# Tile stage of an adaLN mixture-of-experts kernel: another order of loads and steps, gain rows spread by TensorE, four PSUM banks, six products of zeros at the start

### What is the reference?

```python
x                                   # (4, 256, 512): 1024 rows in 4 batches
mod = (silu(c) @ wmod).reshape(4, 6, 1, 512)
sa, ca, ga, sb, cb, gb = (mod[:, i] for i in range(6))
ga = (2 * (ga >= 0) - 1) * maximum(abs(ga), 0.25)     # gb likewise
attn = (w1 @ w2.T) * sparse_mask                       # 512 x 512
h = layernorm(x) * (1 + ca) + sa
x = x + ga * gelu(h @ attn.T + b2)
h = layernorm(x) * (1 + cb) + sb
logits = h @ gate_w.T                                  # 32 experts, top 2, softmax
x = x + gb * sum over the two experts e of w_e * (h @ expert_w[e].T + expert_b[e])
```

### Which lines change?

The four parts of the mask are loaded ahead of the units of `wmod`, unit 4 ahead of the second pair of x. The first batch's GA, SB and CB are no longer broadcast through HBM: TensorE spreads them over 128 partitions into `ps_m` (`spread`) and ScalarE copies them to `bc`; the other three batches still go through HBM. GA is bounded on VectorE. The first pair's `modulate` is shared between ScalarE and VectorE, and `attention(0)` begins with the high parts. `b2_rows` and `b2_pick` have 128 partitions instead of 64, and their product comes first from tile 1 on. The second transposes and the logits go round four PSUM banks (`row_bank`) and four buffers of `g` instead of two. The calls of all engines are reordered, a first GELU is placed ahead on ScalarE, and TensorE does six products of zeros before its first real one.

```diff
@@ -56,9 +56,11 @@
 ROW_SA, ROW_CA, COL_SA, COL_CA = range(4)
-ROW = {GA: 4, SB: 5, CB: 6, GB: 7}
-M_JOBS = 8
+ROW = {GA: 4, SB: 6, CB: 7, GB: 10}
+
+SPREAD = {GA: 5, SB: 8, CB: 9}
 Y_RING = 10
+WARM = 6
 SHARE_STEPS = (1, 6)
 AHEAD = 9
...
+
+        def row_bank(n):
+
+
+            return 2 + n % 2 if n < 4 else n % 4
         def gathered_t(k):
...
+            if n in SPREAD:
+                queue.wait_ge(m_done, SPREAD[n] + 1)
             queue.dma_start(bc[:, n, b0:b1, :].rearrange("p b d -> p (b d)"),
                             mod_rows[n:n + 1, b0:b1, :].rearrange("a b d -> a (b d)").broadcast_to([P, (b1 - b0) * D])
-                            ).then_inc(mod_landed[n] if b0 == 0 else rest_landed[n], 16)
+                            ).then_inc(mod_landed[n], 16)
         def slot3(s):
             return slot(s).rearrange("p (c n) -> p c n", c=NC)
...
+            sp.dma_start(b2_raw, b2.rearrange("(a n) -> a n", a=1).broadcast_to([P, D])
                          ).then_inc(b2_landed, 16)
+            for c in range(NC):
+                load_mask(c)
             load_unit(2)
             load_unit(3)
-            load_mask(0)
-            load_mask(1)
+            load_unit(4)
             load_x(1)
-            load_mask(2)
-            load_mask(3)
-            load_unit(4)
             load_x(2)
             load_unit(5)
             load_unit(6)
@@ -383,16 +391,15 @@
                 sp.wait_ge(m_done, job + 1)
                 load_expert(u, u)
+            sp.wait_ge(lo_ready, 2 * SPLIT)
+            load_expert(0, 0)
             for n in (SB, CB):
                 sp.wait_ge(m_read, ROW[n] + 1)
                 store_row(sp, n)
-            sp.wait_ge(lo_ready, 2 * SPLIT)
-            load_expert(0, 0)
-            for b0, b1 in ((0, 1), (1, NB)):
-                for n in (SB, CB):
-                    sp.wait_ge(mod_stored[n], 16)
-                    broadcast_row(sp, n, b0, b1)
             load_unit(FIRST - 1)
+            for n in (SB, CB):
+                sp.wait_ge(mod_stored[n], 16)
+                broadcast_row(sp, n, 1, NB)
             load_expert(1, 1)
             for n in range(NT):
...
+            def read_spread(n):
+                read_m(SPREAD[n], bc[:, n, 0, :], ps_m[:, SPREAD[n] % 2, :])
+
             def read_col(job, n):
                 read_m(job, mod_col[:, n, :, :],
                        ps_m[:, job % 2, 0:P].rearrange("p (c r) -> p c r", r=QUAD)[:, :, 0:NB])
@@ -480,9 +490,11 @@
                 a.wait_ge(t_done, PAIR * (b + 1))
                 if b == 0:
                     a.wait_ge(m_read, COL_CA + 1)
+
+                t = slice(0, 1 if b == 0 else PAIR)
                 rows = pair_rows[b].rearrange("p (t c m) -> p c t m", t=PAIR, c=NC)
                 for c in range(NC):
-                    s.activation(rows[:, c], pair_ps[b][:, :, c * P:(c + 1) * P], ACT.Identity,
+                    s.activation(rows[:, c, t], pair_ps[b][:, t, c * P:(c + 1) * P], ACT.Identity,
                                  bias=mod_col[:, 0, c, b:b + 1], scale=mod_col[:, 1, c, b:b + 1]
                                  ).then_inc(ht_ready, 1)
...
+                if b == 0:
+                    a.wait_ge(ht_second_ready, NC)
                 s.copy(pair_hi[b].rearrange("p c (t m) -> p c t m", t=PAIR),
...
-                if n >= 2:
-                    a.wait_ge(logits_done, n - 1)
-                s.copy(g[:, n % 2, :], ps_t[:, 2 + n % 2, :]).then_inc(h2t_ready, 1)
+                if n >= NC:
+                    a.wait_ge(logits_done, n - NC + 1)
+                s.copy(g[:, n % NC, :], ps_t[:, row_bank(n), :]).then_inc(h2t_ready, 1)
             def expert_hi(i, u, h):
...
+
+            s.activation(mod_col[:, 0], c_raw[:], ACT.Gelu)
             a.wait_ge(b2_landed, 16)
             s.copy(b2_rows[:], b2_raw).then_inc(b2_hi_done, 1)
             norm_rows(0)
+            attn_cast(0)
             norm_rows(1)
+            attn_cast(1)
+            attn_cast(2)
             read_row(ROW_SA, row_sa)
+            attn_cast(3)
             read_row_plus_1(ROW_CA, row_ca)
-            attn_cast(0)
-            attn_cast(1)
             read_col(COL_SA, 0)
             read_col(COL_CA, 1)
             modulate(0)
-            attn_cast(2)
             pair_cast(0)
             read_row(ROW[GA], row_of[GA])
-            attn_cast(3)
+            gelu(0)
+            read_spread(GA)
+            read_row(ROW[SB], row_of[SB])
             norm_rows(2)
             norm_rows(3)
-            gelu(0)
-            read_row(ROW[SB], row_of[SB])
+            squares(0)
+            gelu(1)
             read_row_plus_1(ROW[CB], row_of[CB])
             norm_rows(4)
             norm_rows(5)
+            read_spread(SB)
+            read_spread(CB)
+            squares(1)
             modulate(1)
             pair_cast(1)
-            gelu(1)
-            squares(0)
             modulate(2)
             pair_cast(2)
-            gelu(2)
-            squares(1)
             norm_rows(6)
             norm_rows(7)
+            gelu(2)
             gelu(3)
             squares(2)
-            copy_h2t(0)
             modulate(3)
             pair_cast(3)
+            squares(3)
+            copy_h2t(0)
             gelu(4)
-            squares(3)
+            squares(4)
             copy_h2t(1)
+            gelu(5)
+            squares(5)
+            copy_h2t(2)
             read_row(ROW[GB], row_of[GB])
-            gelu(5)
-            squares(4)
-            copy_h2t(2)
             gelu(6)
-            squares(5)
+            squares(6)
             copy_h2t(3)
             gelu(7)
-            squares(6)
             copy_h2t(4)
             squares(7)
             copy_h2t(5)
...
+            def modulate_second():
+                v.wait_ge(t_done, PAIR)
+                v.wait_ge(m_read, COL_CA + 1)
+                rows = pair_rows[0].rearrange("p (t c m) -> p c t m", t=PAIR, c=NC)
+                for c in range(NC):
+                    d.tensor_scalar(rows[:, c, 1:2], pair_ps[0][:, 1:2, c * P:(c + 1) * P], mod_col[:, 1, c, 0:1],
+                                    mod_col[:, 0, c, 0:1], ALU.mult, ALU.add).then_inc(ht_second_ready, 1)
+
             def ht_lo_part(b):
                 v.wait_ge(ht_hi_done, b + 1)
                 d.tensor_tensor(pair_lo[b].rearrange("p c (t m) -> p c t m", t=PAIR),
@@ -713,7 +740,10 @@
             def add_attn(n):
                 v.wait_ge(gelu_done, n + 1)
-                v.wait_ge((mod_landed if n < PAIR else rest_landed)[GA], 16)
+                if n < PAIR:
+                    v.wait_ge(m_read, SPREAD[GA] + 1)
+                else:
+                    v.wait_ge(mod_landed[GA], 16)
                 row = act[:, n % 2, :]
                 link(d.tensor_tensor(row, row, bc[:, GA, n // PAIR, :], ALU.mult))
                 d.scalar_tensor_tensor(out=xs[:, n, :], in0=row, scalar=1.0, in1=xs[:, n, :], op0=ALU.mult,
...
-                v.wait_ge((mod_landed if n < PAIR else rest_landed)[SB], 16)
-                v.wait_ge((mod_landed if n < PAIR else rest_landed)[CB], 16)
+                if n < PAIR:
+                    v.wait_ge(m_read, SPREAD[CB] + 1)
+                else:
+                    v.wait_ge(mod_landed[SB], 16)
+                    v.wait_ge(mod_landed[CB], 16)
                 if n >= 2:
                     v.wait_ge(t2_done, n - 1)
...
+            d.memset(act[:, 0, :], 0.0).then_inc(zeros_ready, 1)
             d.memset(c_silu[:], 0.0).then_inc(silu_cleared, 1)
             link(d.memset(before[:, 0, :], 0.0))
             for h in range(2):
...
+            d.tensor_tensor(b2_pick[:], ident[:, 0:1].broadcast_to([P, P]),
+                            ident[:, P // 2:P // 2 + 1].broadcast_to([P, P]), ALU.add
                             ).then_inc(b2_ready, 1)
             v.wait_ge(b2_hi_done, 1)
-            d.tensor_tensor(b2_rows[QUAD:, :], b2_raw[QUAD:, :], b2_rows[QUAD:, :].bitcast(F32), ALU.subtract
+            low = slice(P // 2, P)
+            d.tensor_tensor(b2_rows[low, :], b2_raw[low, :], b2_rows[low, :].bitcast(F32), ALU.subtract
                             ).then_inc(b2_ready, 1)
             mask_attn(0)
             mask_attn(1)
             attn_lo_part(0)
-            first_stats(1)
             mask_attn(2)
             attn_lo_part(1)
             mask_attn(3)
             attn_lo_part(2)
+            attn_lo_part(3)
+            modulate_second()
             ht_lo_part(0)
-            attn_lo_part(3)
+            bound_gain(GA, 0)
+            first_stats(1)
             first_stats(2)
             add_attn(0)
             first_stats(3)
+            add_attn(1)
             ht_lo_part(1)
-            add_attn(1)
             scale_rows(0)
             ht_lo_part(2)
             add_attn(2)
@@ -842,8 +879,8 @@
             add_attn(7)
             scale_rows(6)
             pick(3)
+            scale_rows(7)
             pick_hot(1)
-            scale_rows(7)
             pick(4)
             pick(5)
```

(119 more changed lines are left out.)

### What did one profiled run look like?

One profiled execution on the slowest core, in us unless ns is written; L12 is line 12 of the kernel. 1 busy time (PEld: TensorE's weight loads), 2 busy tenths in 40 slices (PEclk: granted clock), 3 DMA queues, 4 the chain that ended last, 5 costly groups with the idle time before them and its releaser, 6 DMA issues.

```text
span 249.9 us, 3534 instructions
## 1 busy us (share of the span) xinstructions
PE 188.3 (75%) x1042; PEld 137.2 (55%) x1042; DVE 177.8 (71%) x273; ACT 145.9 (58%) x228; POOL 129.8 (52%) x136
## 2 busy tenths in 40 slices
PE   0599594769996686649999999999999999920000
PEld 0488482557784685437677676776776767600000
DVE  0745904664787657855799899798998997626992
ACT  3535638446544370116899798898997988503400
POOL 0030651522233141588768797888887642753770
PEclk9999998679999655559999999999999999985555
DMA  5999959997687480289899999999997521139932
GB/s 153 362 364 387 386 148 312 367 414 328 245 281 288 142 325 0 62 282 315 306 352 345 383 360 346 371 348 368 374 366 265 201 65 33 36 101 394 344 132 84
DMA packets 20586, 67.08 MB, mean 268 GB/s; under 512 B 3612, under 2 KB 4124, under 8 KB 16348
## 3 DMA queue, kind: packets, MB, share of 16 engines
q1 hardware_dynamic: 15848, 56.22, 62.0%
q0 software_dynamic: 4400, 9.52, 11.8%
q10 hardware_dynamic: 324, 1.18, 1.6%
HBM read 60.34 MB, written 10.75 MB: 284 GB/s over the span
## 4 chain that ended last, share of the span: by engine, by line
PE 55%; DMA 14%; DVE 11%; issue 7%; SPq 5%; ACT 4%; POOL 3%; POOLq 0%; DVEq 0%
PE ps_m L1167 12%; PE ps_m L1165 12%; PE ps_m L1166 12%; DMA raw<-in_wmod 5%; PE ps_t L1347 5%; DMA attn_hi<-h_rows,slot_at 3%; PE ps_y L1364 3%; SPq L354 2%; DVE raw L986 2%; DMA bc<-mod_rows 2%; PE ps_y L1165 2%; PE ps_t L1229 2%; PE ps_y L1166 2%; PE ps_y L1167 2%; DMA raw<-y_rows 1%
## 5 line engine op out<-in xcount | busy, mean ns | idle before, releaser
L684 DVE TENSOR_TENSOR w_lo<-raw,w_hi 128x1024 fp32r<-128x1024 f32 x56 | 70.9, 1285 | 13.5 <-ACT w_hi L454 13.3
L454 ACT CAST w_hi<-raw 128x1024 fp32r<-128x1024 f32 x56 | 57.2, 1052 | 6.7 <-DMA raw<-in_w 2.9
L1165 PE MATMUL ps_m<-w_hi,ht_hi 128*96 128x512 f32 x128 | 52.4, 409 | 0.0
L1167 PE MATMUL ps_m<-w_hi,ht_lo 128*96 128x512 f32 x128 | 50.7, 396 | 0.0
L1166 PE MATMUL ps_m<-w_lo,ht_hi 128*96 128x512 f32 x128 | 50.6, 395 | 0.0
L1167 PEld LDWEIGHTS ps_m<-w_hi,ht_lo 128*96 128x96 f32 x128 | 20.9, 163 | 8.9 <-issue 0.2
L1165 PEld LDWEIGHTS ps_m<-w_hi,ht_hi 128*96 128x96 f32 x128 | 21.0, 164 | 6.9 <-issue 0.3
L1166 PEld LDWEIGHTS ps_m<-w_lo,ht_hi 128*96 128x96 f32 x128 | 21.0, 164 | 6.7 <-issue 0.2
L890 DVE TENSOR_TENSOR ht_lo<-ps_t,ht_hi 128x384 fp32r<-128x384 f32 x32 | 17.7, 552 | 7.1 <-ACT ht_hi L607 4.3
L1078 POOL DMA_INDIRECT attn_hi<-h_rows,slot_at x14 | 17.2, 1228 | 7.5 <-DVE slot_at L866 3.8
L1082 POOL DMA_INDIRECT y_rows<-g,slot_at x14 | 15.7, 1125 | 5.8 <-issue 4.6
(11 more groups left out here) (167 smaller groups left out, 400.9 us busy)
## 6 DMA issues: line engine op xcount, KB each, us to landing
raw<-in_wexp SPq DMA_DIRECT2D x26, 1024.0 KB, 9.4
raw<-in_wmod SPq DMA_DIRECT2D x6, 1024.0 KB, 12.9
bc<-in_wexp SPq DMA_DIRECT2D x6, 1024.0 KB, 10.1
raw<-y_rows SPq DMA_DIRECT2D x8, 512.0 KB, 7.3
xs<-in_x SPq DMA_DIRECT2D x4, 512.0 KB, 12.6
h_rows<-h SPq DMA_DIRECT2D x8, 256.0 KB, 2.2
out<-xs SPq DMA_DIRECT2D x8, 256.0 KB, 2.4
bc<-mod_rows SPq DMA_DIRECT2D x2, 768.0 KB, 9.0
```

What stands on the lines that cost most here:

```text
L454: s.copy(w_hi[:, u % 2, c, :], slot3(slot)[:, c, :]).then_inc(hi_ready, 1)
L684: d.tensor_tensor(w_lo[:, j % 2, c, :], slot3(slot)[:, c, :], w_hi[:, j % 2, c, :].bitcast(F32), ALU.subtract).then_inc(lo_ready, 1)
L1165: t_.matmul(out_, l_hi(c), r_hi(c), start=(c == 0), stop=False)
L1167: ins = t_.matmul(out_, l_lo(c), r_hi(c), start=False, stop=(c == NC - 1 and not more))
```

### How long did it take before?

| what | value |
|---|---|
| time, median of 3 runs | 253.83 us (253.46 to 253.99) |
| the profiled execution's own time | 251.85 us |
| its span in the profile | 249.9 us |
| TensorE busy | 188.3 us (75%) |
| VectorE busy | 177.8 us (71%) |
| ScalarE busy | 145.9 us (58%) |
| GpSimd busy | 129.8 us (52%) |
| all DMA engines, mean rate over the span | 268 GB/s |
| mean granted TensorE clock, share of full speed | 0.864 |

### What did the forecast say?

The prediction took the tile stage to be bounded by waits, not one engine. It summed 5 us up to the eighth product and 4.5 us in the routing tail to 9.5 us, giving 244.3 us, range 239.5 to 249.5 us.

### What happened to the run time?

New time over old: 0.9678, so faster.

The changed kernel takes 245.56 us (median of 4 runs, 245.09 to 246.62) beside 253.91 us for the kernel before. The ratio is 0.9678, 95% interval 0.9643 to 0.9713: 3.2% faster, or 8.35 us.

The account below looks back on a forecast made before the run.

Parts of the forecast that it names:

- the two waits that the change takes away: Tile stage: store (3.04 us) and broadcast (5.47 us) before the first gain; routing tail: second transposes waiting for two banks.
- The size of the eighth product's gain: Tile stage: with later pairs prepared in ScalarE's pause, the eighth attention product was expected 5 us earlier.
- the path to the first gain: Tile stage: from GA weights landing at 26.8 us through matmuls, bound, spread and copy; gain about 32.5 us, 8.5 us earlier.
- the place of the third product: Tile stage: third attention product at 44 to 46 us, nearly unmoved, behind ScalarE's two norms, two squares and spread copies.
- what the expert stage passes on: Expert stage: DMA's pause absorbs the prefetch, so the stage should start and end earlier by the same amount.
- the worth of the products of zeros: Kernel start: zeros fill a wait for the first load and warm the clock; under 1 us, off the path.
- the routing tail: Second transposes came 3.32 us apart on two banks; four banks let two rounds overlap, put at 4.5 us.

### Why was the prediction right, and where a step was off?

The forecast was 244.3 us, with 239.5 to 249.5; the change gave 245.56 us against 253.91 us. The time, the direction and the two waits that the change takes away were right. The size of the eighth product's gain, the path to the first gain, the place of the third product, what the expert stage passes on and the worth of the products of zeros were not. Below, the first trace is that of the changed kernel when it was first timed (246.62 us), the second one a trace of the same kernel taken later (245.25 us).

The forecast time was nearer than its terms. It was a gain of 9.5 us: 5 us up to the eighth attention product and 4.5 us in the routing tail. In the two traces these were 2.2 or 4.0 us and 4.3 us, less 1.4 or 1.8 us lost in the expert stage, which gives 5.2 or 6.5 us; the medians give 8.35 us, as the profiled execution of the kernel before was itself 2 us faster than its median. That the time came out only 1.3 us off is in part luck.

**Main cause: two waits were taken off the path, and the banks are worth the most.** First, the second transposes and logits of the routing tail use four PSUM banks instead of two. With the four banks alone in the kernel before it took 248.23 us where that kernel took 253.2 us, 5.0 us less. The whole change, timed on the same chip, took 245.41 us, another 2.8 us less by the medians, though the intervals of the two ratios overlap. With two banks put back in the changed kernel the time was 250.23 us instead of 245.4 us. Second, the first batch's gain and scale rows reach all partitions through TensorE instead of a store to HBM and a broadcast back. With HBM put back in the changed kernel the time was 251.08 us, 5.7 us more. These 5.7 us are not the worth of the spread in the kernel before: in the new order GpSimd does the second pair's root ahead of the store, which so began 3.4 us after its row was ready, against 0.3 us before the change, and the eighth GELU began at 80.1 us, before the change at 77.4 us. Without the spread the new order with its four banks took 251.08 us, more than the 248.23 us of the four banks alone: it gains with the spread and loses without it. How this divides between the single moves of calls was not tried.

**The first gain, put at 32.5 us, came at 34.27 us** in the first trace and at 32.50 us in the second, but not by the path of the forecast, so the hit is in part luck. The forecast counted from the landing of the GA weights at 26.8 us through the row's matmuls, bound, spread and copy. With these weights loaded earlier, the landing held nothing in the first trace, and in the second it held only the row's matmuls, until 24.95 us. What came last was the masked matrix, ScalarE's `modulate` and cast, and the first attention product, behind which the spread stands in TensorE's list; in the second trace the spread row was copied at 31.9 us and the gain then waited for VectorE's own norm statistics. Between the two traces lies TensorE's clock, which fell to 0.50 near 28.1 us in one and stayed at 1.00 in the other: the first attention product began 0.8 us apart and took 4.8 and 3.2 us.

**That most of it would be lost at the third product was right, its place was not.** It was put at 44 to 46 us and began at 47.27 us (46.33 us in the second trace), later than before the change (45.19 us). ScalarE copies two spread rows and does the second squares ahead of the second pair; in the first trace the copies waited for TensorE's spread, in the second the squares waited 1.40 us for GpSimd, whose list had stood behind the store of the GA row (4.74 us). With the second pair moved ahead of all three the product began at 44.09 us, the clock had not fallen, and the kernel took 242.54 us instead of 245.4 us. These two medians come from different chips; the first gather, 2.9 us earlier than in the better of the two traces, bears the size out.

**The eighth product, put 5 us earlier, came 2.2 us earlier** (75.20 against 77.42 us for its GELU; 73.44 us, 4.0 us earlier, in the second trace). From the third product's start to this GELU the stretch did shorten, from 32.2 to 27.9 us, 4.3 us; but it began 2.1 us late, a loss that the sum had taken as nearly nothing.

**The routing tail, put at 4.5 us, was right**: from the eighth GELU to the first gather 24.92 us before, 20.58 us after. Nearly all of it is the banks: with the four banks alone in the kernel before it was 21.13 us.

**The expert stage passed on most of it, not all as forecast.** From the first gather to the end it takes 147.6 us before, 148.9 us in the first trace and 149.4 us in the second. TensorE is busy for 40 of 40 us from 120 to 160 us before and after, and the prefetch did not hold it: the DMA engines were busy for 0.49 of 86 to 92 us and moved 6 GB/s in the page's slice from 92 to 98 us, in which the first gather is issued. In the first trace the clock accounts for the difference: the first expert product begins at 111.1 us before and the clock rises near 113.6 us; after, from 104.5 us, it rises only near 110.0 us. That is 3 us more at the lower level, of which half, 1.5 us, is lost. In the second trace it accounts for less than half: the product begins at 103.4 us and the clock rises near 107.4 us, 1.5 us more at the lower level, of which 0.8 us is lost. Another 0.6 us is a first gather whose rows took longer to arrive, and 0.4 us stays open.

**The products of zeros were called off the path and worth under 1 us; the traces show them to bear on it.** They fill the wait for the first load, and in the first trace a little more than that: the first real product began at 9.35 us, and at 9.04 us without them. The products of the masked matrix behind them are on the chain that ended last, in the first trace with no pause of TensorE over 0.4 us up to 24.9 us, so what these gain from the clock moves on. Without them the first GELU began at 33.18 us instead of 30.37 us at the same clock, and the time was 246.97 us instead of 245.4 us, a difference that the spread of the runs leaves open. The step overlooked that with the GA weights loaded ahead of the second pair of x, their landing no longer ends the wait: in the first trace no product of the first 24 us waits for a load of `wmod`.

In these traces matmuls of 512 columns start 0.43 us apart at the lower of the two levels (1.2 GHz) and 0.23 us at the upper (2.4 GHz). The Trainium skill (TensorE: Matmul & The Clock Gate, the section on the warm and cold matmul gap, "Wait — 56ns, not 53.3ns?") gives 426.7 ns and 215.7 ns for such matmuls; the first agrees with the traces, the second is somewhat shorter than theirs. The same page of the Trainium skill ("What's actually happening") says that the point at which the clock rises at the start of a kernel is variable from run to run; the two traces of the changed kernel fit that, as the same products of zeros took 8.49 us in one and 7.18 us in the other.

### What carries over to other kernels?

When a wait is taken off the path, look for the list that ends next, and price that list as it stands in the new order: here three ScalarE steps ahead of the second pair cost about 2.9 us, a third of what the change won. In a serial tail where each round waits for the reader of its buffer, the number of buffers sets the pace: two more banks were worth 5.0 us by the medians, more than the 2.8 us of all the rest of the change. A pause of TensorE can be paid twice, once as the pause and once in the clock of what follows: the third attention product began at a clock of 0.50 after pauses of 4.8 and 6.2 us and at 1.00 after one of 2.3 us. A move that is timed by putting it back in the new order can look larger than it was in the old one.

### What did the runs show of the hardware that was not expected?

The length of a short pause of TensorE did not by itself decide the clock. Ahead of its first attention product the changed kernel paused for 2.02 us and ran at 0.52 from 28 to 31 us in one execution, and paused for 1.06 us and ran at 1.00 in another; without the zeros it paused for 2.02 us as well and ran the product at 1.00. The first GELU of the changed kernel moved by 2.3 us between its two executions. Zeros as operands were enough to have the real products at full clock early: 0.23 us apart from 11.6 us on, against 0.43 us until 14.7 us without them. The store of one row to HBM took 3.04 us in the kernel before, 4.47 us in the variant that goes through HBM and 4.74 us in the second trace of the changed kernel.
